# Context and weights loaded in a second, host-transposed layout, and constants built beside the first loads

### Which function is being tuned?

```python
def rmsnorm(x, g, eps=1e-05):
    return x * rsqrt(mean(square(x), axis=-1, keepdims=True) + eps) * g
...
q = (hidden_states @ Wq).reshape(B, Sq, H, D)            # Wq 256 x 2048
k = (encoder_hidden_states @ Wk).reshape(B, Skv, H, D)   # Wk, Wv 128 x 2048
v = (encoder_hidden_states @ Wv).reshape(B, Skv, H, D)
q = rmsnorm(q, gq)
k = rmsnorm(k, gk)
scores = einsum('bqhd,bkhd->bhqk', q, k) / sqrt(D)
attn = softmax(scores, axis=-1)
out = einsum('bhqk,bkhd->bqhd', attn, v).reshape(B, Sq, H * D) @ Wo   # Wo 2048 x 256
...
def _weight_quant(w):                                    # w1, w2 704 x 256, w3 256 x 704
    scale = 1.0 / clip(mean(abs(w)), EPS)
    return clip(round(w * scale), -1, 1) / scale
```

### What does the change do?

The host passes the context and Wk a second time, and Wv only, in a layout with the contracted dimension on partitions, and the taps, the columns and the feed-forward weights in the layout in which they are used. The transposes of these on TensorE and the copies of ScalarE behind them are gone; the ternary weights are rounded straight into their final tile. Some 2 MB more are loaded (context and Wk twice). The order of the loads is another, the keys' weights come in two halves, the constants are built at the head of GpSimd's part of the cross-attention, and the products of the last row stand ahead of the queries.

```diff
+def pool_constants(pool, consts, built):
+
+    ident, identb, one, minus_half = consts
+    pool.memset(ident[:, :], 0.0).then_inc(built, 1)
+    pool.memset(one[:, :], 1.0).then_inc(built, 1)
+    pool.memset(minus_half[:, :], -0.5).then_inc(built, 1)
+    pool.wait_ge(built, 3)
+    pool.affine_select(out=ident[:, :], in_=ident[:, :], compare_op=ALU.not_equal, fill=1.0, base=0,
+                       pattern=[[-1, P]], channel_multiplier=1).then_inc(built, 1)
+    pool.wait_ge(built, 4)
+    pool.tensor_copy(identb[:, :], ident[:, :]).then_inc(built, 1)
+    pool.wait_ge(built, BUILT)
...
-        yield None, [("ctx", 0)], None
         for n in range(B + LAG):
             a = n - LAG
             for r in range(Q4):
                 uses = []
-                if n == 0:
-                    uses += [("wk", r)] + [("last",)] * (r == 1) + [("x",)] * (r == 3)
-                if n == 1:
-                    uses += [("wv", r)]
-                if r == 0 and n + 1 < B:
-                    uses += [("ctx", n + 1)]
+                if (n, r) == (0, 3):
+                    uses += [("x",)]
                 if n == 4:
                     uses += [("qT", 1, r)]
                 if n == 5:
@@ -237,17 +236,13 @@
                     uses += [("out", 0, r)]
                 if a >= 2 and r == 0:
                     uses += [("attend", a - 2)]
-                if (n, r) == ROWS:
-                    uses += [("taps",)]
                 if (n, r) == TOTAL:
                     uses += [("total",)]
-                if (n, r) >= TERNARY:
-                    uses += [("ternary", Q4 * (n - TERNARY[0]) + r - TERNARY[1])]
                 yield Q4 * a + r if a >= 0 else None, uses, ("k", n, r) if n < B else None
             if n == 0:
-                yield from queries(0)
                 for half in range(2):
                     yield None, [], ("L", half)
+                yield from queries(0)
...
+            def load_ctx_T(r):
+                sp.dma_start(ctxT[:, 2 * r:2 * r + 2, :], ctx_T[:, 2 * r:2 * r + 2, :]).then_inc(s_ctxT[r], 16)
+
+            def load_keys(half):
+                cols = slice(1024 * half, 1024 * half + 1024)
+                sp.dma_start(wk[:, cols], Wk[:, cols]).then_inc(s_wk[half], 16)
...
+            load_ctx_T(0)
+            load_keys(0)
+            load_keys(1)
+            sp.dma_start(x_sb[:, :, :], x.rearrange("(i b) t d -> (b t) i d", b=GB)).then_inc(s_x, 16)
+            sp.dma_start(ctxLT[:, :], ctx_last_T).then_inc(s_ctxL, 16)
+            sp.dma_start(gcol[:, :], gains).then_inc(s_gains, 16)
+            sp.dma_start(wq[:, :, :], Wq.rearrange("(k p) n -> p k n", p=P)).then_inc(s_wq, 16)
+            load_row(0)
+            sp.dma_start(wvT[:, :, :], Wv_T).then_inc(s_wvT, 16)
+            sp.dma_start(wo[:, :, :], Wo.rearrange("(h d) n -> d h n", d=DH)).then_inc(s_wo, 16)
+            load_ctx_T(1)
+            sp.dma_start(wkT[:, :, :], Wk_T).then_inc(s_wkT, 16)
             load_ctx(0)
-            sp.dma_start(wk[:, :], Wk).then_inc(s_wk, 16)
-            sp.dma_start(x_sb[:, :, :], x.rearrange("(i b) t d -> (b t) i d", b=GB)).then_inc(s_x, 16)
-            sp.dma_start(ctxL[:, :], ctx_in[:, S - 1, :]).then_inc(s_small, 16)
-            sp.dma_start(gcol[:, 0:1], gq.rearrange("(d one) -> d one", one=1)).then_inc(s_small, 16)
-            sp.dma_start(gcol[:, 1:2], gk.rearrange("(d one) -> d one", one=1)).then_inc(s_small, 16)
-            load_row(0)
-            sp.dma_start(wq[:, :, :], Wq.rearrange("(k p) n -> p k n", p=P)).then_inc(s_wq, 16)
+            load_row(1)
+            load_ctx_T(2)
             load_ctx(1)
-            sp.dma_start(wv, Wv).then_inc(s_wv, 16)
-            sp.dma_start(wo[:, :, :], Wo.rearrange("(h d) n -> d h n", d=DH)).then_inc(s_wo, 16)
-            load_row(1)
+            load_ctx_T(3)
...
-                if kind == "ctx":
-                    pe.wait_ge(s_ctx[use[1] // 2], 32)
-                    for i in range(2):
-                        mm = pe.transpose(t[:, i * P:(i + 1) * P], ctx_sb[:, use[1], i, :], ident[:, :])
-                elif kind in ("wk", "wv"):
-                    pe.wait_ge(s_wk if kind == "wk" else s_wv, 16)
-                    w = wk if kind == "wk" else wv
-                    for j in range(4):
-                        h = 4 * use[1] + j
-                        mm = pe.transpose(t[:, j * P:(j + 1) * P], w[:, h * DH:(h + 1) * DH], ident[:, :])
-                elif kind == "last":
-                    pe.wait_ge(s_small, 48)
-                    mm = pe.transpose(t[:, 0:B], ctxL[:, :], ident[0:B, 0:B])
-                elif kind == "x":
+                if kind == "x":
+                    pe.wait_ge(s_built, BUILT)
...
+                    if use[1:] == (0, 0):
+                        pe.wait_ge(s_wkT, 16)
...
-                    if use[2] == 0:
-                        freed(("ctx", use[1]))
-                    pe.wait_ge(s_wk, 16)
+                    if use[2] == 0 and use[1] % 2 == 0:
+                        pe.wait_ge(s_ctxT[use[1] // 2], 16)
+                    if use[1] == 0 and use[2] < 2:
+                        pe.wait_ge(s_wk[half], 16)
...
+            pool_constants(pool, consts, s_built)
...
-        for g in range(NG):
-            sp.dma_start(self.cols[g:P - NG + g + 1:NG, 0:1], w["A_log"].rearrange("(h one) -> h one", one=1)).then_inc(self.s_small, 16)
-        sp.dma_start(self.cols[:, 1:2], w["dt_bias"].rearrange("(h one) -> h one", one=1)).then_inc(self.s_small, 16)
-        sp.dma_start(self.cols[:, 2:3], w["norm_w"].rearrange("(h one) -> h one", one=1)).then_inc(self.s_small, 16)
+        sp.dma_start(self.cols[:, :], w["cols"]).then_inc(self.s_small, 16)
+        sp.dma_start(self.taps[:, :, :], w["taps"]).then_inc(self.s_small, 16)
...
+    def place(self, raw12, raw3, magnitudes):
+
+        n12, n3 = 2 * DC * F, self.FC * D
+        w12 = raw12[:, 0:n12].rearrange("p (i k f) -> p i k f", i=2, f=F)
+        self.raw = [w12[:, 0, :, :], w12[:, 1, :, :], raw3[:, 0:n3].rearrange("p (c d) -> p c d", d=D)]
+        self.ternary = [self.w12T[:, 0, :, :], self.w12T[:, 1, :, :], self.w3T[:, :, :]]
+        self.magnitudes = magnitudes
 
     def load(self, sp):
-        for i in range(2):
-            sp.dma_start(self.w12[:, i, :, :], self.ws[i].rearrange("(j p) d -> p j d", p=self.WR)).then_inc(self.s_w[i], 16)
-        sp.dma_start(self.w3s, self.ws[2].rearrange("(k p) f -> p k f", p=P)).then_inc(self.s_w[2], 16)
+        for i in range(3):
+            sp.dma_start(self.raw[i], self.ws[i]).then_inc(self.s_w[i], 16)
...
+def heads_T(w):
+
+    return np.ascontiguousarray(w.reshape(C, H, DH).transpose(2, 1, 0))
...
+        own["ctx_T"] = np.ascontiguousarray(own["ctx_1024"].transpose(2, 0, 1))
+        own["ctx_last_T"] = np.ascontiguousarray(own["ctx_1024"][:, S - 1, :].T)
```

More of the change, by code:

```diff
@@ L68, in sem, with constants @@
         return self.ctx.enter_context(self.nc.semaphore(f"{self.part}_{name}"))
-def constants(nc, top):
+BUILT = 5
+def constants(top):
     ident = top.sb("ident", [P, P])
@@ L76, in constants @@
     minus_half = top.sb("minus_half", [P, 2 * H])
[L77 to L89, removed]
-    return ident, identb, one, minus_half
+    return ident, identb, one, minus_half
+def pool_constants(pool, consts, built):
[9 more added lines that the diff above has]
+    pool.wait_ge(built, BUILT)
 def log1p_coefficients(degree):
@@ L107, in tile_stats, with cross_attention @@
         dve.bn_aggr(mv[:, i, :], six[:, i, :]).then_inc(done, 1)
-def cross_attention(nc, top, consts, x_sb, x, ctx_in, Wq, Wk, Wv, Wo, gq, gk, early, ffn):
+def cross_attention(nc, top, consts, x_sb, x, ctx_in, ctx_T, ctx_last_T, Wq, Wk, Wk_T, Wv_T, Wo, gains, early, ffn):
     ident, identb, one, minus_half = consts
@@ L194, in cross_attention @@
     small = m.ps("small", [P, 2, 512])
-    s_x, s_wq, s_wk, s_wv, s_wo, s_small = (m.sem(n) for n in ("x", "wq", "wk", "wv", "wo", "smalls"))
+    s_x, s_wq, s_wkT, s_wvT, s_wo, s_gains, s_ctxL = (m.sem(n) for n in ("x", "wq", "wkT", "wvT", "wo", "gains", "ctxL"))
+    s_wk = [m.sem(f"wk{i}") for i in range(2)]
+    s_built = m.sem("built")
     s_ctx = [m.sem(f"ctx{i}") for i in range(B // 2)]
+    s_ctxT = [m.sem(f"ctxT{i}") for i in range(B // 2)]
     s_row = [m.sem(f"row{i}") for i in range(NT)]
@@ L208, in cross_attention @@
     MAGNITUDES, TOTAL, SCALES = [(5, 0), (5, 1), (5, 2)], (6, 0), (6, 1)
-    SCALED, ROUNDED, TERNARY = [(6, 2), (6, 3), (7, 0)], [(7, 1), (7, 3), (8, 1)], (8, 2)
-    ROWS = (7, 0)
+    SCALED, ROUNDED = [(6, 2), (6, 3), (7, 0)], [(7, 1), (7, 3), (8, 1)]
     def quarters():
@@ L259, in quarters @@
                      ("last attend", 3), ("out", 1, 2), ("out", 1, 3)], None
-        yield None, [("ternary", t) for t in range(Q4 * (B + LAG - TERNARY[0]) - TERNARY[1], ffn.TURNS)], None
     plan = list(quarters())
@@ L269, in small_bank @@
         return small[:, small_use[use] % 2, :]
```

(132 more changed lines are left out.)

2 lines of the change are left out of this document (removed).

### Where does the old version spend its time?

The page is one execution under the profiler, slowest core; times in us unless marked ns, Lnnn a source line. Parts: engine busy times, 40 slices in busy tenths (PEclk is TensorE's granted clock), DMA queues, the critical chain, the costliest instruction groups (busy, mean ns, idle before and its releaser), DMA issues. The chain is left out here.

```text
span 434.2 us, 5398 instructions; the slowest of 8 cores (413.3 to 434.2 us)
## 1 busy us (share of the span) xinstructions
PE 371.1 (85%) x1690; PEld 258.5 (60%) x1690; DVE 274.5 (63%) x638; ACT 224.5 (52%) x426; POOL 226.5 (52%) x317
## 2 busy tenths in 40 slices
PE   0999899989989979997769999998975678699854
PEld 0534664445645547574549888887754567699722
DVE  0436136967557766401868888989757999535675
ACT  1456665757969724613477876675132245322142
POOL 5668986779854752405334222109888910246210
PEclk9999999999999988886678888887869688668865
DMA  5895200610000050000089210020130110110000
GB/s 142 283 298 103 103 2 0 150 50 2 0 12 1 1 171 23 0 2 0 9 195 321 97 23 3 9 66 5 22 74 1 29 19 2 27 22 2 1 2 24
DMA packets 22074, 24.87 MB, mean 57 GB/s; under 512 B 10454, under 2 KB 19950, under 8 KB 20382
## 3 DMA queue, kind: packets, MB, share of 16 engines
q1 hardware_dynamic: 22046, 24.53, 20.8%
HBM read 22.48 MB, written 2.03 MB: 56 GB/s over the span
## 5 line engine op out<-in xcount | busy, mean ns | idle before, releaser
L441 PE MATMUL xa_wide<-xa_wk,xa_ctxT 128*128 128x512 f32 x128 | 62.8, 614 | 0.0
L540 ACT ACTIVATE xa_sq<-xa_wide 128x1024 f32<-128x1024 f32 (+1 forms) x38 | 38.6, 1020 | 19.3 <-PE xa_wide L441 18.2
L734 POOL TENSOR_TENSOR xa_rk<-xa_rk,top_minus_half 128x16 f32<-128x16 f32 x16 | 46.6, 2912 | 1.3
L585 DVE TENSOR_REDUCE xa_ssk<-xa_sq 128x8 f32<-128x1024 f32 x32 | 38.9, 1214 | 12.3 <-ACT xa_sq L540 12.3
L1224 PEld LDWEIGHTS da_banks<-da_kq,da_kx 128*128 128x128 f32 x256 | 37.7, 229 | 5.9 <-issue 4.0
L1224 PE MATMUL da_banks<-da_kq,da_kx 128*128 128x128 f32 x256 | 38.6, 317 | 1.8 <-DVE da_prod L1502 1.8
L1480 DVE SCALAR_TENSOR_TENSOR da_kq<-da_banks,dw_taps,da_kq 128x248 f32<-128x248 f32 (+2 forms) x96 | 37.1, 457 | 1.0 <-ACT da_kq L1377 0.9
L1203 PE MATMUL da_banks<-da_xnT,da_wvg 128*128 128x256 f32 x128 | 36.5, 448 | 0.3 <-ACT da_kq L1439 0.3
L1203 PEld LDWEIGHTS da_banks<-da_xnT,da_wvg 128*128 128x128 f32 x128 | 28.5, 230 | 6.3 <-issue 1.0
L441 PEld LDWEIGHTS xa_wide<-xa_wk,xa_ctxT 128*128 128x128 f32 x128 | 22.3, 195 | 16.6 <-issue 16.3
L1172 POOL TENSOR_TENSOR da_pairs<-da_pairs,da_kq 128x512 f32<-128x512 f32 x8 | 10.1, 1265 | 40.2 <-ACT da_kq L1439 20.3
(11 more groups left out here) (295 smaller groups left out, 859.4 us busy)
## 6 DMA issues: line engine op xcount, KB each, us to landing
dw_wk<-in_L_xattn_Wq SPq DMA_DIRECT2D x1, 2048.0 KB, 13.7
xa_wo<-in_L_xattn_Wo SPq DMA_DIRECT2D x1, 2048.0 KB, 20.0
dw_wq<-in_L_attn_Wq SPq DMA_DIRECT2D x1, 2048.0 KB, 11.7
dw_wk<-in_L_attn_Wk SPq DMA_DIRECT2D x1, 2048.0 KB, 10.7
da_wo<-in_L_attn_Wo SPq DMA_DIRECT2D x1, 2048.0 KB, 12.1
da_wvg<-in_L_attn_Wv SPq DMA_DIRECT2D x1, 2048.0 KB, 18.1
da_wvg<-in_L_attn_Wg SPq DMA_DIRECT2D x1, 2048.0 KB, 20.2
dw_wk<-in_L_ffn_w SPq DMA_DIRECT2D x2, 704.0 KB
```

Source lines behind the costliest of these rows:

```text
L441: mm = pe.matmul(out, ctxT[:, use[1], i * P:(i + 1) * P], wk[:, cols], start=True, stop=True)
L540: act.activation(sq[0:rows, n % 2, :], values, ACT.Square).then_inc(s_sq, 1)
L585: dve.tensor_reduce(dst[:, 8 * half:8 * half + 8], sq[0:rows, n % 2, :].rearrange("p (h d) -> p h d", d=DH), AX.X, ALU.add).then_inc(s_red, 1)
L734: pool.tensor_tensor(rk[:, at, :], rk[:, at, :], minus_half[:, 0:H], ALU.pow).then_inc(s_rk, 1)
```

### What were the times without the change?

| | before |
|---|---|
| measured time, median of 3 (lowest to highest) | 420.01 us (419.12 to 422.13) |
| the profiled execution, span of its slowest core | 434.2 us |
| spans of the 8 cores in it | 413.3 to 434.2 us |
| busy, share of the span: TensorE / VectorE / ScalarE / GpSimd | 85% / 63% / 52% / 52% |

### What did the forecast say?

TensorE was taken to bound the cross-attention, the first 197 us. Early 4.7, context 2.6, taps 1.6, ternary 2.0 and end 0.3 sum to 11.2 us, less 1.5 gives 9.7: 420.0 to 410.3 us, range 403 to 416.5.

### Faster or slower?

The kernel now needs 3.0% less time.

The changed kernel takes 408.45 us (median of 4 runs, 407.54 to 409.14), the kernel before 420.55 us (419.12 to 422.13, the four runs beside it). The ratio is 0.9696, interval 0.9671 to 0.9721: 12.1 us between the medians, where 9.7 us were forecast, and inside the range. Timed again on another chip it was 0.9778, interval 0.971 to 0.9847, from two executions (407.38 and 411.05 us).

The account below looks back on a forecast made before the run.

Parts of the forecast that it names:

- the sum: Whole kernel: 4.7 early, context 2.6, taps 1.6, ternary 2.0 and 0.3 at the end make 11.2 us; less 1.5, 9.7.
- The first product at 7.5 us, 5 us sooner: Start of cross-attention: first key product moves from 12.82 us to near 7.5, as loads are issued about 1.6 us sooner.
- The queries end 3 us sooner, and 4.7 us of the early stage survive GpSimd's chain: Early cross-attention: GpSimd's 30.4 us norm chain follows the queries; of 5 + 2.9 + 2.5 us only 3 + 1.7 survive.
- Later stages: 6.2 us of transposes off a busy TensorE, less 1.5 for busy VectorE and GpSimd: Later cross-attention: context about 2.6, taps 1.6, ternary 2.0 us leave TensorE; 1.5 off, VectorE and GpSimd busy two thirds.
- The early transposes, 2.9 + 2.5 us for Wk and Wv: Early cross-attention: weight transposes of 2.9 + 2.5 us leave TensorE, counted within the early stage that survives only as 4.7.
- 0.3 us at the end for the last ternary turns: End of cross-attention: ternary turns outside the loop run beside the final LayerNorm; removing them gives perhaps 0.3 us.
- The other side, a lower clock and delayed loads: Whole kernel: packed TensorE gets a lower clock sooner, 2 MB more loads delay Wq and Wo 10 us: 425 us; slower 0.04.

### Why was the prediction right, and where its steps were not?

The main cause is the transposes taken from TensorE's queue in the cross-attention, with the layout that goes with them. With all its transposes and the old layouts put back, but the earlier first loads, the constants beside them and the last row's products ahead of the queries kept, the kernel took 418.51 us, the same as before the change (ratio 1.000, interval 0.9971 to 1.0028), while the changed kernel stood at 0.9696 and, timed again, at 0.9778. The total came out near the forecast (12.1 us where 9.7 were said) in part by luck: the gain before batch 1 was half of what was counted, and behind it came gains that the sum did not have.

Below, batch n stands for VectorE's first copy of the keys' norms of that batch, and half clock for a stretch in which TensorE was granted 0.50 (1.2 GHz) after it had waited, against 1.00 (2.4 GHz) on other cores after the same wait.

- *The first product at 7.5 us, 5 us sooner.* Nearly: 8.2 us against 12.7 (medians over the cores, 6.3 to 10.4 against 11.8 to 13.1), 4.5 us sooner.
- *The queries end 3 us sooner, and 4.7 us of the early stage survive GpSimd's chain.* The mechanism held, the size was off: the query norms began only 1.0 us sooner (median 32.3 against 33.3 us), since the last row's products (3.8 us) now stand ahead of the queries, and at batch 1 the lead was 2.3 us. GpSimd's chain took 30 us as before, and TensorE, which had come 2.2 us after its end (66.35 against 64.17 us, where 1.7 were counted), now waited 1.1 to 1.9 us for it. With the queries put first again the norms began at 29.6 us, TensorE met the end of the chain without a wait, and batch 1 came 3.2 us and the next layer 3.6 us sooner than in the changed kernel. In the kernel with all transposes back the earlier start likewise shrank from 3.0 us at batch 0 to 1.2 at batch 1. What it is worth with the queries left in front was not run.
- *Later stages: 6.2 us of transposes off a busy TensorE, less 1.5 for busy VectorE and GpSimd.* This is the step that failed. From batch 1 to the next layer the kernel gained 9.1 us (122.7 to 113.6), but the transposes themselves gave only about 3 of the 6.2 us, as an estimate from the stretches in which each kind was put back: 0.9 for the context's where 2.6 were counted, 2.2 for the taps' and ternary ones where 3.6 were. The other 6 us are three terms that the sum had at nothing. About 2.1 us are the host's layout of the feed-forward weights, on 128 partitions instead of 88: VectorE's rounding passes take 0.9 us instead of 1.2 and TensorE's wait for it fell from 3.18 to 1.92 us, and ScalarE's passes over the same weights take 1.46 us instead of 1.99, worth 0.4 us in each of two stretches; taps', ternary transposes and this layout, put back together, cost 4.9 us (4.3 at the same granted clock), and no run parts them. About 2.1 us are the meeting of VectorE and GpSimd below. The last 1.7 us are half clock: it fell on cores 1 and 5 of the four of before between batches 2 and 3 and on none of the changed kernel's, and behind batch 6 on all four and on five of eight.
- *The early transposes, 2.9 + 2.5 us for Wk and Wv.* Put back alone they cost 1.2 us at batch 0 and 1.5 at batch 1, since GpSimd's chain ends after them; the cores spread by 3 us there, so this is a rough size.
- *0.3 us at the end for the last ternary turns.* None: from VectorE's addition to the next layer it takes 3.58 us in both kernels.
- *The other side, a lower clock and delayed loads.* The clock came and the loss did not. On six of the eight cores the changed kernel was granted 0.81 in part of its first 48 us (30 to 46 us on core 0), where before had 1.00 on every core and the second profile of the changed kernel too; batch 1 came at 72.2 us in the one and 72.3 in the other. Without the last ternary transposes TensorE idles 3.65 us ahead of the next layer and runs its start at half clock for 7 to 10 us on every core, where before had such a stretch of 7 us a little later, and the layers behind take 217 us in both kernels. The 0.6 to 0.8 of the second half that the forecast feared were those of core 6; core 4 had 0.90 from 200 to 410 us. The 2 MB more are loaded while TensorE waits for no load but the first.

The meeting of VectorE and GpSimd lies between batches 1 and 2. GpSimd scales the second four batches' queries there (128 x 2048, 3.6 us) while VectorE normalises probabilities. Timelines of VectorE and GpSimd in the kernel before:

```profile
82.07 3.76 DVE L594 TENSOR_SCALAR xa_pn<-xa_probs,xa_rrec 128x257 f32<-128x257 f32 x1
```

```profile
82.07 3.61 POOL L726 TENSOR_TENSOR xa_qn<-xa_qn,xa_rq 128x2048 f32<-128x2048 f32 x1
```

and in the changed kernel, profiled core, then its core 4:

```profile
82.33 1.46 DVE L572 TENSOR_SCALAR xa_pn<-xa_probs,xa_rrec 128x257 f32<-128x257 f32 x1
...
80.02 3.62 POOL L705 TENSOR_TENSOR xa_qn<-xa_qn,xa_rq 128x2048 f32<-128x2048 f32 x1
```

```profile
79.68 3.75 DVE L572 TENSOR_SCALAR xa_pn<-xa_probs,xa_rrec 128x257 f32<-128x257 f32 x1
...
79.67 3.61 POOL L705 TENSOR_TENSOR xa_qn<-xa_qn,xa_rq 128x2048 f32<-128x2048 f32 x1
```

VectorE's op, which takes 0.35 us elsewhere, ends 0.15 us behind GpSimd's, however long that still has to run. Before, the two began together and VectorE lost the whole of it; in the changed kernel it came 2.3 us into it, except on core 4, and there the stretch from batch 1 to batch 2 is 13.9 us as before, against 11.8 to 12.0 on the others. In the three experiments that put the context's transposes back on TensorE it is 13.9 us on all 24 cores, in the five profiles without them (the changed kernel's second among them) 11.8 us on all 40. So about 2.1 of the 12 us are a meeting that the context's transposes bring about and that the forecast did not see. The Trainium skill, "SBUF — State Buffer", section "SBUF: two separate sides", says that VectorE, in the modes that use both its ports, and GpSimd take a shared pair of ports as an exclusive lock for a whole instruction, and the one that comes later fully blocks; the traces agree, with 3.76 us against 0.35 us; in which mode VectorE's op ran, no row shows.

### What carries over to other kernels?

Taking work out of the fullest queue pays less than its busy time where another engine's chain joins behind it: 5.4 us of early transposes were worth some 1.5 us. 3.6 us of late ones, put back together with their old layout, cost 4.9, some 2 of that for passes of VectorE and ScalarE over 88 partitions instead of 128. Before moving a product ahead of another, look at which long chain on a slow engine starts from its result; 3.8 us of products put ahead of the queries cost 3.2 to 3.6 us. A wait of TensorE can cost more than its length: look at the granted clock behind it, on every core. When an experiment puts an old consumer back, put its loads back in the old place too, or it measures a new wait.

### What did the runs show of the hardware?

- A VectorE op of 128 x 257 with both sides in SBUF waits for a running GpSimd op: 3.76 or 1.46 us instead of 0.35, ended 0.15 us behind the end of GpSimd's op each time. The profile shows the wait as busy time of VectorE. A reduction of 1.21 us and ops that read PSUM (0.43 us) ran at their usual time beside the same GpSimd op.
- After TensorE had waited 1.9 us for GpSimd, core 4 of the changed kernel was granted 0.50 (1.2 GHz) until 66 us and core 5 stayed at 1.00 (2.4 GHz): the same four products took 3.49 us and 1.94 us. In the second profile the clock fell there on cores 3, 4 and 6.
- The first products of the changed kernel took up to 1.19 us each where the usual one takes 0.59, twelve of them 6.8 to 8.4 us from start to end on the eight cores against 5.6 at the later pace of 1.88 us for four, while the rows give a granted clock of 1.00 for 8 to 18 us. So 1.2 to 2.7 us go there; before, part of that slow stretch fell on transposes, and the first four products took 3.56 us against 1.88 later. The Trainium skill, "TensorE: Matmul & The Clock Gate", section "What's actually happening", says that an idle TensorE starts at 1.2 of its 2.4 GHz, which would double these times; the clock rows here do not show it, so that it is the reason stays open.
